# Reordering the attention pipeline of an early-fusion block: part copies, maxima and heads

**Profiler page.** One profiled execution on the slowest core, in us unless ns is written; L12 is line 12 of the kernel. 1 busy time (PEld: TensorE's weight loads), 2 busy tenths in 40 slices (PEclk: granted clock), 3 DMA queues, 4 the chain that ended last, 5 costly groups with the idle time before them and its releaser, 6 DMA issues.

```text
span 835.4 us, 18057 instructions
## 1 busy us (share of the span) xinstructions
PE 734.0 (88%) x6488; PEld 587.4 (70%) x6488; DVE 602.4 (72%) x2020; ACT 408.7 (49%) x809; POOL 375.5 (45%) x647
## 2 busy tenths in 40 slices
PE   2379999967499999999999999988799999999994
PEld 2368888866356767766667667655588898888894
DVE  7948898997378887888888787777255656566552
ACT  4723454343256666666666666654633333333320
POOL 3457999984065454445555444443512210222200
PEclk9699999987779999999999999999999999999998
DMA  7421222112423332222333322220000000000000
GB/s 244 144 64 52 76 64 66 37 43 74 126 72 93 94 95 72 70 78 75 85 94 95 94 75 72 72 73 3 2 1 26 26 26 26 1 26 26 27 26 25
DMA packets 49426, 53.02 MB, mean 63 GB/s; under 512 B 6049, under 2 KB 46905, under 8 KB 49337
## 3 DMA queue, kind: packets, MB, share of 16 engines
q1 hardware_dynamic: 49337, 51.87, 21.2%
HBM read 17.78 MB, written 5.24 MB: 28 GB/s over the span
## 4 chain that ended last, share of the span: by engine, by line
PE 67%; DVE 13%; POOL 6%; ACT 5%; issue 5%; DMA 1%; SPq 1%; DVEq 0%; ACTq 0%; POOLq 0%
PE psum L109 13%; PE psum L111 12%; PE psum L110 12%; PE psum L705 6%; PE psum L1349 4%; PE psum L1303 3%; PE psum L1234 2%; DVE psum L1141 2%; PE psum L1338 2%; POOL parts L965 2%; DVE ff_g_hi L1590 2%; PE psum L1339 2%; POOL prob L1431 2%; PE psum L1241 2%; PE psum L1353 2%
## 5 line engine op out<-in xcount | busy, mean ns | idle before, releaser
L1049 ACT ACTIVATE prob<-psum 128x448 f32<-128x448 f32 x256 | 118.8, 550 | 21.7 <-PE psum L1339 21.0
L1431 POOL TENSOR_SCALAR_AFFINE_SELECT prob<-prob 128x256 f32<-128x256 f32 x256 | 100.0, 405 | 42.9 <-ACT prob L1049 38.7
L1564 ACT ACTIVATE ff_g<-psum,b_gelu 128x512 f32<-128x512 f32 x72 | 49.5, 688 | 130.5 <-PE psum L111 129.3
L1141 DVE CUSTOM_DVE_ANT_0 psum<-psum,mask_m 128x256 f32<-128x256 f32 x256 | 101.4, 457 | 13.8 <-PE psum L1303 12.8
L1590 DVE TENSOR_SCALAR ff_g_hi<-ff_g 128x512 fp32r<-128x512 f32 x72 | 44.3, 615 | 79.1 <-ACT ff_g L1564 79.1
L109 PE MATMUL psum<-w_dn_hi,ff_g_hi 128*128 128x256 f32 x288 | 81.5, 283 | 8.3 <-DVE ff_g_lo L1592 8.3
L110 PE MATMUL psum<-w_dn_lo,ff_g_hi 128*128 128x256 f32 x288 | 80.4, 279 | 0.0
L111 PE MATMUL psum<-w_dn_hi,ff_g_lo 128*128 128x256 f32 x288 | 80.2, 279 | 0.0
L1141 DVE DVE_READ_ACCUMULATOR2_ANT nmax<- 128x1 f32 x512 | 71.1, 139 | 0.1
L1530 POOL TENSOR_SCALAR ff_ve<-ff_mv 128x4 f32<-128x4 f32 x9 | 2.5, 281 | 151.0 <-DVE ff_mv L1496 150.9
L1141 DVE CUSTOM_DVE_ANT_0 psum<-psum,mask_q 128x128 f32<-128x128 f32 x256 | 68.2, 326 | 1.5
(11 more groups left out here) (227 smaller groups left out, 2181.5 us busy)
## 6 DMA issues: line engine op xcount, KB each, us to landing
q_st<-parts SPq DMA_DIRECT2D x96, 144.0 KB, 2.9
k_st<-parts SPq DMA_DIRECT2D x96, 144.0 KB, 2.6
x_raw<-in_x SPq DMA_DIRECT2D x16, 256.0 KB, 2.7
xt_raw<-in_xt SPq DMA_DIRECT2D x16, 256.0 KB, 2.7
out_h<-ff_out SPq DMA_DIRECT2D x16, 256.0 KB, 2.5
v_rep<-v_txt_dram SPq DMA_DIRECT2D x16, 128.0 KB
fold_up<-in_w_exp SPq DMA_DIRECT2D x1, 1028.0 KB, 10.5
fold_dn<-in_w_con SPq DMA_DIRECT2D x1, 1024.0 KB, 5.9
```

What stands on the lines that cost most here:

```text
L1049: act.activation(prob[:, i % HSLOTS], k.psum[:, SCORE_BANKS[i % 3], 0:W_KT1 + S], ACT.Exp).then_inc(s["exp_done"], 1)
L1141: return dve.tensor_tensor_reduce(scores, scores, mask, -1.0, KEEP, ALU.add, ALU.min, out)
L1431: pool.affine_select(out=v, in_=v, compare_op=ALU.is_ge, fill=0.0, base=0, pattern=[[0, 2], [1, P]], channel_multiplier=-1).then_inc(s["se ...
L1564: act.activation(g[:, c % 2], k.psum[:, UB[c % 2]], ACT.Gelu, bias=k.b_gelu[:, c:c + 1]).then_inc(s["g_ready"], 1)
```

**Starting point.**

| what | value |
|---|---|
| median of 3 runs | 836.93 us (835.06 to 837.1) |
| profiled execution: time, span | 837.09 us, 835.4 us |
| granted TensorE clock, mean over the span | 0.963 |
| busy share: TensorE, VectorE, ScalarE, GpSimd | 88%, 72%, 49%, 45% |
| busy in the stretch 342.9 to 366.5 us (about one full step): TensorE, VectorE, ScalarE, GpSimd | 22.50, 19.42, 15.48, 12.03 us |
| granted clock in that stretch | 1.00 |
| issue pace on TensorE in that step, start to next start: one head of s; m0; m1; mt; one group of v | 0.20; 0.25; 0.53; 0.24; 1.10 us |

**Task.**

```python
h = tok_mixer(x)                                   # (16, 256, 256)
h = concatenate([h, txt], axis=1)                  # (16, 288, 256)
n = layernorm(h)
q, k, v = n @ Wq + bq, n @ Wk + bk, n @ Wv + bv    # 16 heads of 16
scores = where(causal, q k^T / 4, -10000)          # per batch and head, 288 x 288
h = h + (softmax(scores) @ v) @ Wo + bo
h = h + ffn(layernorm(h))                          # butterfly feed-forward, 256 -> 1024 -> 256
```

**Change tried.** The query and key parts are copied (SyncE's queue) ahead of the text rows of the values, which were first. ScalarE writes the first middle part before it takes the values out of PSUM. VectorE computes the next batch's statistics ahead of the rest parts, and the first group's image maxima (m0, m1) right after the context's low part, before the residual add. TensorE issues m0 of the first group before the values' projection and m1 after it; each waits only for the rest parts that free its own banks. ORDER now lists single heads and a new sequence. GpSimd computes the first low part before the text columns, the second one before mask 4, and the text rows of the values before mask 12.

```diff
--- before.py
+++ after.py
@@ -1001,15 +1001,6 @@
             if b := turn.batch(3):
                 sp.wait_ge(s["mT_ready"], b.n + 1)
                 sp.dma_start(q_st[b.stack][SR:SR + NPARTS], mrow[:]).then_inc(mrow_loaded[b.stack], 16)
-            if b := turn.batch(2):
-                if starts(b):
-                    sp.wait_ge(s["v_txt_out"], 1)
-                    sp.dma_start(k.v_txt_dram.rearrange("(t p) d -> p t d", p=P), v_txt).then_inc(s["v_txt_stored"], 16)
-                    sp.wait_ge(s["v_txt_stored"], 16)
-                wait_since(sp, s["v_rep_put"], b.n - 1)
-                wait_since(sp, s["v_rep_in"], b.n * 16)
-                sp.dma_start(v_rep[b.parity][:], k.v_txt_dram[LT * b.n:LT * b.n + LT].unsqueeze(0).broadcast_to([4, LT, D])
-                             ).then_inc(s["v_rep_in"], 16)
             if b := turn.batch(1):
                 u = b.stack
                 if starts(b):
@@ -1028,6 +1019,15 @@
                         if of == r:
                             sp.dma_start(stack[i:SR:len(slots)].rearrange("d (a t) q -> d a (t q)", t=2),
                                          parts[:, r, x]).then_inc(stack_loaded[u], 16)
+            if b := turn.batch(2):
+                if starts(b):
+                    sp.wait_ge(s["v_txt_out"], 1)
+                    sp.dma_start(k.v_txt_dram.rearrange("(t p) d -> p t d", p=P), v_txt).then_inc(s["v_txt_stored"], 16)
+                    sp.wait_ge(s["v_txt_stored"], 16)
+                wait_since(sp, s["v_rep_put"], b.n - 1)
+                wait_since(sp, s["v_rep_in"], b.n * 16)
+                sp.dma_start(v_rep[b.parity][:], k.v_txt_dram[LT * b.n:LT * b.n + LT].unsqueeze(0).broadcast_to([4, LT, D])
+                             ).then_inc(s["v_rep_in"], 16)
         run_steps(step, BATCH, 4)
 
     def scalar(act):
@@ -1081,11 +1081,12 @@
                 round_ct(b)
             if ends(b):
                 k.feed_first["round_xt"](act)
+            if own_b and not starts(own_b):
+                round_middle(act, own_b, 0)
             if b := turn.batch(2):
                 leave_v(b)
             if own_b and not starts(own_b):
-                for x in range(2):
-                    round_middle(act, own_b, x)
+                round_middle(act, own_b, 1)
             if turn.is_step(2):
                 guard_mix(act)
                 act.wait_ge(s["v_txt_ps"], 1)
@@ -1140,22 +1141,25 @@
 
             return dve.tensor_tensor_reduce(scores, scores, mask, -1.0, KEEP, ALU.add, ALU.min, out)
 
-        def maxima(b, g):
-            if g == 0:
-                wait_since(dve, s["mp_ready"], b.n)
-            dve.wait_ge(s["m0_ps"], b.n * GROUPS + (g + 1))
-            for j in range(4):
-                last = negated_max(dve, nmax[:, 0, 4 * g + j:4 * g + j + 1], k.psum[:, 0, P * j:P * j + P], k.mask_q[:, 0:P])
-            last.then_inc(s["m0_max"], 1)
-            dve.wait_ge(s["m1_ps"], b.n * GROUPS + (g + 1))
-            for j in range(4):
-                last = negated_max(dve, nmax[:, 1, 4 * g + j:4 * g + j + 1],
-                                   k.psum[:, 1 + j // 2, L * (j % 2):L * (j % 2) + L], mask_m1[:])
-            last.then_inc(s["m1_max"], 1)
-            dve.wait_ge(s["mt_ps"], b.n * GROUPS + (g + 1))
-            if g == 0:
-                wait_since(dve, s["txt_spread"], b.n)
-            negated_max(dve, nmax_txt[:, g:g + 1], k.psum[:, 3, 0:S], mask_mt[:]).then_inc(s["mt_max"], 1)
+        def maxima(b, g, which):
+            if which == 0:
+                if g == 0:
+                    wait_since(dve, s["mp_ready"], b.n)
+                dve.wait_ge(s["m0_ps"], b.n * GROUPS + (g + 1))
+                for j in range(4):
+                    last = negated_max(dve, nmax[:, 0, 4 * g + j:4 * g + j + 1], k.psum[:, 0, P * j:P * j + P], k.mask_q[:, 0:P])
+                last.then_inc(s["m0_max"], 1)
+            elif which == 1:
+                dve.wait_ge(s["m1_ps"], b.n * GROUPS + (g + 1))
+                for j in range(4):
+                    last = negated_max(dve, nmax[:, 1, 4 * g + j:4 * g + j + 1],
+                                       k.psum[:, 1 + j // 2, L * (j % 2):L * (j % 2) + L], mask_m1[:])
+                last.then_inc(s["m1_max"], 1)
+            else:
+                dve.wait_ge(s["mt_ps"], b.n * GROUPS + (g + 1))
+                if g == 0:
+                    wait_since(dve, s["txt_spread"], b.n)
+                negated_max(dve, nmax_txt[:, g:g + 1], k.psum[:, 3, 0:S], mask_mt[:]).then_inc(s["mt_max"], 1)
 
         def split_maxima(b):
             n = b.n
@@ -1192,6 +1196,8 @@
                 k.feed_first["stats"](dve)
             if out_b:
                 normalise_ctx(out_b)
+            if (next_b := turn.batch(0)) and next_b.n > 1:
+                stats(dve, next_b)
             if own_b and not starts(own_b):
                 for x in range(2):
                     leave_rest(dve, own_b, x)
@@ -1199,8 +1205,9 @@
                 rest_ct(out_b)
             if ends(out_b):
                 k.feed_first["rest_xt"](dve)
-            if (next_b := turn.batch(0)) and next_b.n > 1:
-                stats(dve, next_b)
+            if max_b:
+                maxima(max_b, 0, 0)
+                maxima(max_b, 0, 1)
             if out_b:
                 add_residual(out_b)
             if probs_b:
@@ -1210,7 +1217,8 @@
                     dve.wait_ge(s["b_ps"], 1)
                     dve.tensor_tensor(k.rows[:, ATT_BO], k.rows[:, ATT_BO], k.psum[:, 5, 0:D], ALU.add).then_inc(s["b_out"], 1)
                 if max_b:
-                    maxima(max_b, g)
+                    for which in range(3) if g else (2,):
+                        maxima(max_b, g, which)
             if max_b:
                 split_maxima(max_b)
         run_steps(step, BATCH, 4)
@@ -1289,13 +1297,15 @@
 
                 if g == 0:
                     all_stacked(pe, b)
-                    pe.wait_ge(s["rest_h"], 2 * min(b.n + 2, BATCH))
+                    pe.wait_ge(s["rest_h"], min(2 * b.n + 3, 2 * BATCH))
                 wait_since(pe, s["m0_max"], b.n * GROUPS + g)
                 for j, h in enumerate(heads):
                     last = pe.matmul(k.psum[:, 0, P * j:P * j + P], q[0:SR, h, 0:P], kk[0:SR, h, 0:P], start=True, stop=True)
                 last.then_inc(s["m0_ps"], 1)
             elif which == 1:
 
+                if g == 0:
+                    pe.wait_ge(s["rest_h"], min(2 * b.n + 4, 2 * BATCH))
                 wait_since(pe, s["m1_max"], b.n * GROUPS + g)
                 for c in range(2):
                     for j in range(2):
@@ -1313,10 +1323,10 @@
                                      stop=True)
                 last.then_inc(s["mt_ps"], 1)
 
-        def scores_transposed(b, pair):
+        def scores_transposed(b, h):
             q, kk = q_st[b.stack], k_st[b.stack]
             rows = slice(0, SR + NPARTS)
-            if pair == 0:
+            if h == 0:
                 if b.n == 0:
                     pe.wait_ge(s["ones_set"], 3)
                     pe.wait_ge(s["ones_in"], 16 * STACKS)
@@ -1324,20 +1334,19 @@
 
                 pe.wait_ge(s["v_ready"], min(b.n + 2, BATCH))
                 pe.wait_ge(s["v_rep_put"], b.n + 1)
-                for h in range(NH):
-                    j = h % 4
-                    last = pe.matmul(k.psum[LT * j:LT * j + LT, 6, LT * (h // 4):LT * (h // 4) + LT],
-                                     kk[rows, h, L:S], q[rows, h, L:S], start=True, stop=True)
+                for i in range(NH):
+                    j = i % 4
+                    last = pe.matmul(k.psum[LT * j:LT * j + LT, 6, LT * (i // 4):LT * (i // 4) + LT],
+                                     kk[rows, i, L:S], q[rows, i, L:S], start=True, stop=True)
                 last.then_inc(s["stt_ps"], 1)
-            for h in (2 * pair, 2 * pair + 1):
-                out = k.psum[:, SCORE_BANKS[h % 3]]
-                if h == 2:
-                    wait_since(pe, k.h_done, b.n)
-                if h > 2:
-                    pe.wait_ge(s["exp_done"], b.n * NH + (h - 2))
-                pe.matmul(out[:, 0:W_KT1], kk[rows, h, P:L], q[rows, h, P:S], start=True, stop=True)
-                pe.matmul(out[:, W_KT1:W_KT1 + S], kk[rows, h, 0:P], q[rows, h, 0:S], start=True,
-                          stop=True).then_inc(s["st_ps"], 1)
+            out = k.psum[:, SCORE_BANKS[h % 3]]
+            if h == 2:
+                wait_since(pe, k.h_done, b.n)
+            if h > 2:
+                pe.wait_ge(s["exp_done"], b.n * NH + (h - 2))
+            pe.matmul(out[:, 0:W_KT1], kk[rows, h, P:L], q[rows, h, P:S], start=True, stop=True)
+            pe.matmul(out[:, W_KT1:W_KT1 + S], kk[rows, h, 0:P], q[rows, h, 0:S], start=True,
+                      stop=True).then_inc(s["st_ps"], 1)
 
         def weigh_values(b, g):
             v = v_aug[b.parity]
@@ -1378,7 +1387,9 @@
                 pe.wait_ge(s["m1_max"], BATCH * GROUPS)
```

(23 more changed lines are left out.)

**Effect.** The edit saved 2.6% of the run time.

The changed kernel takes 814.71 us (median of 4 runs, 813.19 to 815.34), against 836.98 us before: ratio 0.9736, 95% interval 0.9717 to 0.9756. The span of the profiled execution falls from 835.4 to 812.6 us.

What follows compares the result with a forecast made beforehand. It took the scores, maxima and weighing phase, with TensorE's waits, as where full steps lose time: 13.85 - 12.2 - 0.3 = 1.35 us saved, less 0.3 is 1.05, times 13 is 13.7 us, so 823 us, range 814 to 836.

Steps and rivals of the forecast that it cites:

- 1.05 us saved in each of 13: Full attention steps: phase of 13.85 us falls to 12.2 and starts 0.3 later, saving 1.35, less 0.3 for unseen waits.
- VectorE as the limit of a full step: Step's end: next transposes wait 0.39 us for maxima; VectorE gets about 2.5 us of maxima before the residual add, idling 0.84.
- a wait for the later residual add: Scores and weighing phase: 0.6 us of waiting left, as the first text product and head 2 need the residual add.
- GpSimd's pieces off the way to the first weighing: First weighing starts only at 356.64 because GpSimd first does second low part (1.35 us) and text values (0.37 us).
- 0.3 us for the fourth weighing: Scores and weighing phase: 0.3 us of waiting left at the fourth weighing, for text context and masks.
- 0.3 us for waits that it hadn't seen: Each full step: 0.3 us taken off the 1.35 us saving for unseen waits, leaving 1.05 us.
- the 0.25 us at the second weighing: Scores and weighing phase: 0.25 us of waiting left for masks at the second weighing.
- what is left of the phase without these waits: TensorE work in the scores, maxima and weighing phase after the output projection: falls from 11.8 to 11.05 us.
- the phase: Scores, maxima and weighing after the output projection: lasts 13.85 us before, 12.2 forecast, starting 0.3 us later.
- The strongest way to the other side: Residual add behind 2.5 us of maxima delays head 2, nothing recovered: 13 steps lose 14 us, 851 us; slower had chance 0.09.
- the delay of head 2: Score phase: residual add behind 2.5 us of maxima moves head 2 about 1.1 us later.

**Why the prediction had the direction right and half of the gain missing.**

The main cause of the outcome: the change gains 22.3 us from two separate things of nearly equal size. One stall that happened once, at the start of the attention pipeline, went (11.9 us in the trace), and twelve full steps became 0.89 us shorter each (10.65 us).

**The forecast of 823 us was 8.3 us above the measured 814.71, inside its range of 814 to 836 by 0.7 us.** It counted only full steps: 1.05 us saved in each of 13, 13.7 us. The traces have twelve such steps with 0.89 us each, 10.65 us, so that term was 3 us too high. The 11.9 us of the stall were not in the sum at all. That the range still held the result is luck: its lower end was not drawn with a second gain in mind.

**The step that failed: the prediction took the saving of the full steps as the whole effect, and priced the copies' new place at nothing.** In the kernel before, SyncE's queue waited for the text values to be written, stored and landed before it issued batch 1's part copies, and ScalarE had to wait 11.28 us for those before it could write the next parts. That step took 34.48 us. With only that one step's order changed in the kernel before, it took 24.15 us, the kernel took 826.4 us (ratio 0.9879), and the full steps stayed at 23.84. With the old queue order put back in the changed kernel, in every step, the long step returned (31.80 us). The trace of before shows it without any run: among the waits of the pipeline's first steps stands one of ScalarE for a DMA of the parts, 11.3 us in a single wait, and one step is 9 to 10 us longer than its neighbours (34.48 us against 25.38 and 24.55).

**Part of the stall is the clock.** In the 34.48 us step the mean granted clock was 0.70, a mixture of TensorE's two levels of 1.2 and 2.4 GHz, and TensorE sat idle for 7.60 us in it. The granted clock was 1.00 when this idle time began at 220.85 us, 0.63 from 224 to 226 us and 0.50 from 226 to 240 us, although TensorE worked again from 228.45; it was back at 1.00 from 242 us. With the queue order of that one step changed it was 0.93. The Trainium skill, "TensorE: Matmul & The Clock Gate", section "Part 1: The HAM clock gate", says that the throttled state is the default and activity releases it; the trace agrees, 0.70 in the step with the long idle time and 1.00 in the next step. With that edit TensorE's busy time for the same products fell from 25.20 to 20.16 us and its idle time in the step from 9.28 to 3.99 us. By this trace about half of the 10.3 us taken off is faster products and half is less waiting; this is an estimate, as not all of TensorE's busy time holds up the step.

**VectorE as the limit of a full step: right.** The prediction named the 0.39 us in which the next transposes wait for maxima at the end of a step, and put the first group's maxima into VectorE's idle time. The maxima take VectorE some 13 us after the residual add, and before the change their end released the next transposes. With only that undone, in the new order of the rest, steps rose from 22.95 to 24.14 us and the kernel to 832.1 us; 0.12 of these 1.19 us a step, and 4.5 us behind the last transposes, went with a lower granted clock in that trace. What the earlier maxima are worth in the old order was not measured. The price that the prediction set on it, a wait for the later residual add, is 0.35 us of idle TensorE where 0.6 was forecast.

**The order of heads and products: it pays only together with the earlier maxima.** With only the old order put back, steps took 23.59 us (823.44 us in all), because VectorE then idled 1.18 us for a product that came behind a weighing, and the next transposes again waited 0.36 us for maxima. So the changed kernel without its new order is 0.25 us a step faster than the kernel before, without its earlier maxima it is no faster (24.14 us against 23.84, some 24.0 without the stretch of low clock), and with both it is 0.89 us faster. All of these kernels hold the other pieces of the change too, the late load of the text values among them; a kernel with those alone was not run, so the two cannot be priced one by one.

**GpSimd's pieces off the way to the first weighing: no part of the gain in the new order.** The prediction read 1.72 us of low part and text values ahead of the masks as the reason why the first weighing started late; TensorE's idle time there was 0.33 us. In an otherwise changed kernel whose text values were loaded early, putting GpSimd's order back gave 807.91 us against 808.69 without, and steps of 22.59 against 22.63 us. GpSimd's low parts ran there with no wait for ScalarE's middle parts, and after two masks GpSimd waited 0.23 us for ScalarE's exponentials: it was no longer what the first weighing waited for. Whether GpSimd's move helps in the kernel before was not tried: in the changed kernel with only the old order of heads put back, the first weighing no longer waited, but the maxima have moved there too.

**A cost that was only allowed for.** The load of the text values is now queued behind the last part copy. In the step shown it was 3.87 us on its way, GpSimd waited 0.24 us for it, and TensorE stood idle 0.66 us ahead of the fourth weighing, against 0.38 where the load goes out early. With the copies first in one step only, the full steps took 22.63 us and the kernel 808.69 us: the changed place is right once and costs 0.3 us in each later step. The prediction had 0.3 us for the fourth weighing and 0.3 us for waits that it hadn't seen. Its saving of 1.05 us a step came near the 1.01 us of the step shown with most of its terms off: the wait for the residual add was 0.35 us for 0.6, the 0.25 us at the second weighing did not show, the fourth weighing waited 0.66 us for 0.3, what is left of the phase without these waits was 11.28 us for 11.05, and the phase began 0.25 us later than forecast. Together that is 0.34 us to the bad, which the allowance of 0.3 us happened to cover.

**The strongest way to the other side, 851 us if the delay of head 2 were never recovered,** did not happen. Head 2 did start 1.28 us later in the step (11.92 us into it against 10.64, where 1.1 was forecast), but the score phase shortened from 13.85 to 12.29 us all the same. The phase itself started 0.55 us later, not 0.3.

The Trainium skill, "DMA: Bandwidth & Descriptors", section "Anatomy of one DMA — SWDGE (gpsimd) path", says that DMA engines don't wait on semaphores and that a wait happens on the issuing sequencer. The trace agrees: SyncE waited 15.1 us at the store of the text values, and the part copies listed behind it waited with it.

**What to carry to other kernels.**

Before pricing a reordering by its steady step, list all step lengths and look at the one that stands out: a queue that waits in program order can hold one step up for longer than all the full steps lose together (a stall of 11.9 us against 10.65 us in twelve steps here). In a queue with several customers, put each transfer by when its data is ready and when it is wanted, and not in one order for all steps; the first round can want another than the rest. When an engine sets the end of a step, first fill its idle time ahead of its first dependence, then order its suppliers so that it never starves; doing only the second gained nothing here.

**What the runs showed of the hardware.**

- One DMA costs SyncE about 0.6 us of issue time here: three part copies back to back took 1.90 us. Twelve at that pace keep the queue busy for an estimated 7.6 us of a step of some 22.6 us, so a load that stands behind them goes out that much later even if none of them waits.
- Products with 288 columns start every 0.24 us at the low clock (0.50 granted from 216 to 218 us in the changed kernel) and every 0.13 us at the high one (1.00 from 220 us), as its chain of waits shows around 219.6 us:

```profile
219.19 0.24 PE psum L109
219.43 0.23 PE psum L110
219.65 0.13 PE psum L111
219.78 0.13 PE psum L109
```

- The stall was thus paid twice in the kernel before: the clock fell while TensorE waited, and stayed low for longer than the wait itself. This is its stretch from 226 to 240 us (busy time of TensorE, its weight loads, VectorE, ScalarE, GpSimd, then the granted clock, 0.50):

```profile
226.00:240.00 14.00, 11.55 (x100) 6.84 (x104) 10.38 (x53) 9.70 (x21) 8.40 (x18) 0.50 0.49 139
```
